# One table of a recommendation tower moved from one-hot lookup to gather, with low parts by whole tables and other paddings

**Profile.** How to read it: one execution, slowest core, us unless ns; L and a number is a source line. 1 busy time by engine, 2 the same in 40 slices (tenths; PEclk the granted TensorE clock), 3 DMA queues, 4 the chain that set the end, 5 groups by cost and what they waited for, 6 DMA issues and landing times.

```text
span 109.9 us, 2648 instructions
## 1 busy us (share of the span) xinstructions
PE 103.5 (94%) x1063; PEld 91.6 (83%) x1063; DVE 77.3 (70%) x179; ACT 58.0 (53%) x138; POOL 65.5 (60%) x68
## 2 busy tenths in 40 slices
PE   6879999949999999999999999999999899999992
PEld 6537888828888888899999999999989798999970
DVE  4299999999999999999916903965089421893121
ACT  0894747999429539152416853844065621663110
POOL 3787777877777777887877777777777100000000
PEclk9995899999999999999999999999999999999999
DMA  2999999999999982111112122222122100000000
GB/s 42 242 248 232 253 259 276 270 246 258 258 227 332 331 231 64 40 51 42 33 46 54 49 54 48 63 57 52 49 54 66 30 6 0 6 0 0 0 0 1
DMA packets 6576, 12.55 MB, mean 114 GB/s; under 512 B 2819, under 2 KB 3831, under 8 KB 6437
## 3 DMA queue, kind: packets, MB, share of 16 engines
q1 hardware_dynamic: 4314, 8.12, 29.1%
q0 software_dynamic: 1920, 3.94, 13.8%
q10 hardware_dynamic: 330, 0.34, 0.9%
HBM read 12.39 MB, written 0.00 MB: 113 GB/s over the span
## 4 chain that ended last, share of the span: by engine, by line
PE 73%; DVE 18%; ACT 4%; ACTq 2%; issue 1%; DVEq 0%
PE ps_big L358 20%; PE ps_big L427 14%; PE ps_m L451 13%; DVE one_hot L554 11%; PE ps_m L464 6%; DVE lo L563 6%; PE ps_t L405 5%; PE ps_m L378 5%; PE ps_big L378 4%; PE ps_m L449 4%; ACTq L268 1%; ACT L723 1%; PE ps_t L476 1%; PE ps_m L476 1%; ACT table_mem L253 1%
## 5 line engine op out<-in xcount | busy, mean ns | idle before, releaser
L315 POOL DMA_INDIRECT vecs<-in_tbl,idx x60 | 64.7, 1078 | 19.2 <-issue 18.0
L554 DVE TENSOR_SCALAR one_hot<-ids_b,row_no 125x1024 fp32r<-125x1024 int16 (+1 forms) x62 | 35.7, 621 | 2.1 <-ACT ids_b L723 2.1
L358 PE MATMUL ps_big<-one_hot,hi 125*128 125x512 f32 x64 | 25.3, 395 | 1.5 <-DVE lo L563 1.5
L358 PE MATMUL ps_big<-one_hot,lo 125*128 125x512 f32 x64 | 25.0, 390 | 0.0
L246 DVE COPY table_mem<-ps_big 30x128 f32<-30x128 f32 x32 | 9.0, 282 | 12.0 <-PE ps_big L427 11.4
L692 ACT CAST hi<-table_mem 125x512 fp32r<-125x512 f32 (+1 forms) x20 | 11.5, 642 | 11.1 <-PE ps_big L358 6.5
L451 PE MATMUL ps_m<-table_mem 128*128 128x128 f32 x128 | 16.9, 275 | 0.0
L427 PEld LDWEIGHTS ps_big<-xT 128*64 128x64 f32 x512 | 15.3, 138 | 0.7 <-issue 0.3
L427 PE MATMUL ps_big<-xT 128*64 128x54 f32 x512 | 15.8, 220 | 0.0
L563 DVE TENSOR_TENSOR lo<-table_mem,hi 125x512 fp32r<-125x512 f32 (+1 forms) x22 | 15.6, 710 | 0.0
L451 PEld LDWEIGHTS ps_m<-table_mem 128*128 128x128 f32 x128 | 15.6, 192 | 0.0
(11 more groups left out here) (62 smaller groups left out, 112.1 us busy)
## 6 DMA issues: line engine op xcount, KB each, us to landing
table_mem<-in_tbl SPq DMA_DIRECT2D x8, 448.0 KB
table_mem<-in_tbl SPq DMA_DIRECT2D x2, 560.0 KB
table_mem<-in_w_pairs SPq DMA_DIRECT2D x1, 1024.0 KB, 15.2
vecs<-in_tbl,idx POOLq DMA_INDIRECT x60, 2.9
table_mem<-in_W_top SPq DMA_DIRECT2D x2, 256.0 KB, 11.1
table_mem<-in_W_top SPq DMA_DIRECT2D x1, 512.0 KB, 13.9
table_mem<-in_tbl SPq DMA_DIRECT2D x8, 52.0 KB
dense_s<-in_dense SPq DMA_DIRECT2D x1, 256.0 KB, 7.9
```

The source lines that it names most:

```text
L315: nc.gpsimd.indirect_dma_start(vecs[:, t % 2, COLD.index(f), :], None, tables[f], bass.IndirectOffsetOnAxis(ap=idx[:, t, f:f + 1].bitcast( ...
L358: last = nc.tensor.matmul(ps_big[:, 2 * (p % 2) + i, :], part_of(part, p, i, c), hot[:, i, :], start=(c == 0 and part is hi), stop=(c == P ...
L554: nc.vector.tensor_scalar(dst, src, row, None, ALU.is_equal).then_inc(one_hot_ready, 1)
```

**Starting point.**

- median of 3 runs: 111.87 us (111.84 to 113.25)
- the profiled execution, its time: 111.85 us
- its span: 109.9 us
- TensorE matmul busy: 103.5 us (94%)
- VectorE busy: 77.3 us (70%)
- ScalarE busy: 58.0 us (53%)
- GpSimd busy: 65.5 us (60%)
- granted TensorE clock, 5 to 10 us and 10 to 15 us: 0.81 and 0.84
- granted TensorE clock, from 15 us on: 1.00

**Computes.**

```python
e = jnp.stack([tbl_0[ids[:, 0]], ..., tbl_25[ids[:, 25]]], axis=1)
all_vecs = jnp.concatenate([dense_proj[:, None, :], e], axis=1)      # 512 x 27 x 128
interactions = jnp.einsum('bnd,bmd->bnm', all_vecs, all_vecs)
z = jnp.concatenate([dense_proj, interactions[:, rows, cols]], axis=1)   # rows < cols: 351 pairs
h = jnp.concatenate([z, r_dense_proj], axis=1)                        # 607
h = jnp.maximum(h @ W_top1 + b_top1, 0.0)                             # 512
h = jnp.maximum(h @ W_top2 + b_top2, 0.0)                             # 256
y = h @ W_top3                                                        # 1
```

**Change tried.** Table 5 leaves the last hot group and becomes a gathered field, so that all four units have four fields, and the dense vector takes another slot. Low parts are made by one instruction for each table, no longer two. VectorE builds the ten one-hots of the first table in a row, then takes its low part; TensorE does all products with the high part, then all with the low part. The first table comes in three pieces on other queues. ScalarE writes the zero padding of xT, four small DMAs write that of gram from zero rows of the weights. TensorE gets five matmuls without a use of their result ahead of the dot products of tile 1. On ScalarE the copy of unit 12 stands before the last copies of tile 2.

```diff
--- before.py
+++ after.py
@@ -5,12 +5,12 @@
 P = 128
 SLOTS = 30
 
-HOT_GROUPS = [[1], [0, 9], [12, 16], [17, 19], [22, 25], [4, 5]]
+HOT_GROUPS = [[1], [0, 9], [12, 16], [17, 19], [22, 25], [4]]
 HOT_SLOTS = [29, 20, 10, 22, 24, 26]
 SLOT_COPIES = {29: 0, 20: 1, 10: 28}
-UNITS = [[2, 3, 6, 7], [8, 10, 11, 13], [14, 15, 18, 20], [21, 23, 24]]
+UNITS = [[2, 3, 5, 6], [7, 8, 10, 11], [13, 14, 15, 18], [20, 21, 23, 24]]
 UNIT_SLOTS = [2, 6, 12, 16]
-DENSE_SLOT = 19
+DENSE_SLOT = 27
 
 QUAD = 32
 CHUNKS = 4
@@ -83,7 +83,7 @@
         BUILT_TO.append(sum(PC[:p + 1]))
 
     LAST = NG - 1
-    PIECES = [(0, 2), (2, 5), (5, 8), (8, 10)]
+    PIECES = [(0, 2), (2, 5), (5, 10)]
     assert PC[0] == PIECES[-1][1]
     HALF = B // 2
     assert PC[LAST] % 2 == 0 and HOT_SLOTS[LAST] not in SLOT_COPIES
@@ -268,21 +268,21 @@
                 queue.dma_start(raw[0][a:e, 0, first:end], rows[a:e, first:end]).then_inc(first_in[piece], 16)
 
         def hi_done(j, half):
-            return 2 * j + half + 1 + (len(PIECES) - 2) if j > 0 else (2, 4)[half]
+            return len(PIECES) + 2 * (j - 1) + half + 1
 
         block = ctx.enter_context(nc.Block())
 
         @block.sync
         def _(sp):
             sp.dma_start(idx[:, 0, :], ids[:, 0, :]).then_inc(idx_first, 16)
+            load_first(sp, 0)
             load_first(sp, 1)
-            load_first(sp, 3)
             sp.dma_start(idx[:, 1:, :], ids[:, 1:, :]).then_inc(idx_rest, 16)
             load_tables(sp, 1)
             sp.dma_start(dense_s[:, :, :], dense[:, :, :]).then_inc(dense_in, 16)
             for p in range(2, NG):
                 load_tables(sp, p)
-            sp.wait_ge(lo_ready, 2 * TABLES_TO[2])
+            sp.wait_ge(lo_ready, TABLES_TO[2])
             sp.dma_start(w1d[:, 0, :], w1[0:D, :]).then_inc(w1_in, 16)
             sp.dma_start(w1d[:, 1, :], w1[D + PAIRS:D + PAIRS + D, :]).then_inc(w1_in, 16)
             sp.dma_start(w1p[:, :, :], w1_pairs).then_inc(w1_in, 16)
@@ -291,6 +291,11 @@
                 sp.dma_start(b2s[:, :], b2.rearrange("(c p) -> p c", p=P)).then_inc(bias_in, 16)
                 sp.dma_start(w2s[:, :, :], w2.rearrange("(c p) n -> p c n", p=P)).then_inc(w2_in, 16)
                 sp.dma_start(w3s[:, :], w3.rearrange("(c p) o -> p (c o)", p=P)).then_inc(w2_in, 16)
+            sp.wait_ge(lo_ready, TABLES_TO[3])
+            for g in range(4):
+                rows = slice(QUAD * g + SLOTS, QUAD * g + QUAD)
+                sp.dma_start(gram[rows].rearrange("p r c b -> p r (c b)"), w1_pairs[rows, 0:2, :]
+                             ).then_inc(gram_zeroed, 16)
             sp.wait_ge(y_copied, TILES)
             sp.dma_start(y_out.rearrange("b o -> o b"), y_row[:, :]).then_inc(y_stored, 16)
             sp.wait_ge(y_stored, 16)
@@ -328,19 +333,19 @@
                     nc.tensor.matmul(ps_ids[j % AT_ONCE][0:RP, :], pick[:, j:j + 1].to_broadcast([RP, RP]), ids_r[:, :],
                                      start=True, stop=True).then_inc(ids_spread, 1)
 
-            def look_up_first(part, half):
+            def look_up_first(part):
                 n = PC[0]
-                for c in range(half * n // 2, half * n // 2 + n // 2):
+                for c in range(n):
                     if part is hi:
                         pe.wait_ge(one_hot_ready, c + 1)
                         pe.wait_ge(hi_ready, [i for i, (a, e) in enumerate(PIECES) if a <= c][-1] + 1)
-                    elif c == half * n // 2:
-                        pe.wait_ge(lo_ready, half + 1)
+                    elif c == 0:
+                        pe.wait_ge(lo_ready, 1)
                     last = nc.tensor.matmul(ps_big[:, 0, :], part_of(part, 0, 0, c), one_hot[:, c // 2, c % 2, :],
                                             start=(part is hi and c == 0), stop=(part is lo and c == n - 1))
                     if part is lo and c % 2 == 1 and c < n - 1:
                         last.then_inc(one_hot_used, 1)
-                if part is lo and half == 1:
+                if part is lo:
                     last.then_inc(group_sums, 1)
 
             def look_up(p):
@@ -351,7 +356,7 @@
                     pe.wait_ge(one_hot_ready, BUILT_TO[p - 1] + c + 1)
                     if c == 0:
                         pe.wait_ge(hi_ready, hi_done(TABLES_TO[p] - 1, 1))
-                        pe.wait_ge(lo_ready, 2 * TABLES_TO[p])
+                        pe.wait_ge(lo_ready, TABLES_TO[p])
                     hot = one_hot[:, (SLOT_AT[p] + c) % RING]
                     for i in range(len(HOT_GROUPS[p])):
                         for part in (hi, lo):
@@ -366,7 +371,7 @@
                 if half == 0:
                     pe.wait_ge(group_moved, LAST - 1)
                     pe.wait_ge(hi_ready, hi_done(NT - 1, 1))
-                    pe.wait_ge(lo_ready, 2 * NT)
+                    pe.wait_ge(lo_ready, NT)
                 n = PC[LAST]
                 for c in range(n):
                     built = half * n + c
@@ -478,18 +483,17 @@
                 last.then_inc(y_sums, 1)
 
             def stay_warm(where, n):
+                if where is ps_t[1]:
+                    pe.wait_ge(xT_act, moved_by_act(NU * 2))
                 for i in range(n):
                     nc.tensor.matmul(where[:, i % 2, :], still[:], still[:], start=True, stop=True)
 
             pe.wait_ge(still_ready, 1)
             stay_warm(ps_big[:, 0, :].rearrange("p (a b) -> p a b", b=P), 4)
             spread_ids(0, 5)
-            look_up_first(hi, 0)
-            look_up_first(lo, 0)
-            spread_ids(5, 8)
-            look_up_first(hi, 1)
-            spread_ids(8, NT)
-            look_up_first(lo, 1)
+            look_up_first(hi)
+            spread_ids(5, NT)
+            look_up_first(lo)
             pe.wait_ge(ident_ready, 1)
             transpose_dense()
             for p in range(1, LAST):
@@ -502,6 +506,7 @@
             dot_products(0)
             look_up_half(1)
             transpose_unit(8)
+            stay_warm(ps_t[1], 5)
             dot_products(1)
             layer1(0)
             transpose_unit(9)
@@ -553,15 +558,13 @@
                         dst, src = half_slot(c)[:, 0:two], src[:, :, at]
                 nc.vector.tensor_scalar(dst, src, row, None, ALU.is_equal).then_inc(one_hot_ready, 1)
 
-            def take_lo(p, i, half):
+            def take_lo(p, i):
                 j = TABLES_TO[p] - len(HOT_GROUPS[p]) + i
-                n = PC[p] // 2
-                cs = slice(half * n, half * n + n)
-                dve.wait_ge(hi_ready, hi_done(j, half))
-                if p == 2 and i == half == 0:
+                dve.wait_ge(hi_ready, hi_done(j, 1) if p > 0 else len(PIECES))
+                if p == 2 and i == 0:
                     dve.wait_ge(group_sums, 1)
-                nc.vector.tensor_tensor(part_all(lo, p, i)[:, cs], raw[p][:, i, cs],
-                                        part_all(hi, p, i)[:, cs].bitcast(fp32), ALU.subtract).then_inc(lo_ready, 1)
+                nc.vector.tensor_tensor(part_all(lo, p, i), raw[p][:, i], part_all(hi, p, i).bitcast(fp32),
+                                        ALU.subtract).then_inc(lo_ready, 1)
 
             def take_unit(s):
                 dve.wait_ge(transposed, s + 1)
@@ -606,29 +609,17 @@
             dve.wait_ge(row_no_ready, 1)
 
             for c in range(PC[0]):
-                if c in (4, 8):
-                    take_lo(0, 0, c // 8)
                 build(0, c)
-            for c in range(PC[1]):
-                if c < 4:
-                    take_lo(1, c // 2, c % 2)
-                build(1, c)
-            nc.vector.memset(xT[:, :, SLOTS:], 0.0).then_inc(xT_padded, 1)
-            for p in range(2, NG):
-                build(p, 0)
-                for c in range(1, 2 * PC[p] if p == LAST else PC[p]):
-                    if c <= 2 * len(HOT_GROUPS[p]):
-                        take_lo(p, (c - 1) // 2, (c - 1) % 2)
-                    if p == LAST and c == PC[p] - 2:
-                        nc.vector.memset(gram[:], 0.0).then_inc(gram_zeroed, 1)
-                    if p == LAST and c == PC[p]:
-                        dve.wait_ge(w1_in, 48)
-                        nc.vector.tensor_tensor(w1d[:, 0, :], w1d[:, 0, :], w1d[:, 1, :], ALU.add
-                                                ).then_inc(w1d_added, 1)
+            take_lo(0, 0)
+            for p in range(1, NG):
+                for c in range(2 * PC[p] if p == LAST else PC[p]):
+                    if c in (1, 3)[:len(HOT_GROUPS[p])]:
+                        take_lo(p, c // 2)
                     build(p, c)
-
+            dve.wait_ge(w1_in, 48)
+            nc.vector.tensor_tensor(w1d[:, 0, :], w1d[:, 0, :], w1d[:, 1, :], ALU.add).then_inc(w1d_added, 1)
             dve.wait_ge(bias_in, 32)
-            dve.wait_ge(gram_zeroed, 1)
+            dve.wait_ge(gram_zeroed, 64)
             take_main(0, 0, LEFT)
             take_main(0, 0, RIGHT)
             take_main(0, 1, LEFT)
@@ -751,15 +742,16 @@
```

(13 more changed lines are left out.)

**Outcome.** Slower: a run takes 2.6% more time than it did.

The kernel after takes 115.42 us in the median of 4 runs (114.49 to 116.43), beside 111.88 us before: the ratio is 1.026, with a 95% interval from 1.015 to 1.037, taken from the means and without the slowest run after. It is slower; whether by more than 2%, the interval leaves open. The profiled execution after is that slowest run: 116.43 us, 1.0 us above the median, at a span of 114.6 us, so its single times stand a little high.

A forecast was written before the change was run, and what follows sets the result against it. GpSimd's 64 gathers were taken to bound the end: dot products 3 start at 92.4 us, 20.9 us more give span 113.3, profiled time 115.3, plus 0.6 for the clock makes 115.9 us, range 113.0 to 118.3.

The forecast's parts named there:

- the chain of gathers on GpSimd: GpSimd: gathers issued without a stop, 1.25 us each when late, decide the end; table 5 makes 64 instead of 60.
- Only just in time: End of the gathers before the change: the 60th lands at 87.1 us, last transposes of the chain run from 87.14.
- TensorE's saved work: TensorE, last group: half the matmuls go, 2.4 us, but this ends in a wait for the last unit of gathers.
- The last gather: GpSimd, 64th gather: four more put its start at 89.64 us, 88.5 after 1.1 given back; it lands at 91.0.
- what the gathers get back from VectorE's lighter last group: GpSimd beside VectorE's last builds: seven gathers took 12.4 us instead of 8.8; 1.1 of these 3.6 us come back.
- The fall of the clock: TensorE, starved for several us before dot products 3: its granted clock may fall, 0.6 us on average.
- Dot products of tile 3: TensorE after the last transposes and layer 2: start at 92.4 us instead of 88.98, then 20.9 us to the end.
- Its chance of 0.78 for a loss of over 2%: Whole kernel: slower by over 2% 0.78, within 2% 0.16, faster by over 2% 0.06.
- The strongest way to the other side: All 3.6 us of the disturbed gathers come back and the clock holds: 112.8 us, no measurable change; within 2% had 0.16.

**Why the prediction was right, and where two of its terms missed.**

The forecast was 115.9 us with a range from 113.0 to 118.3, slower than before; the kernel took 115.42 us, against 111.88.

**The main cause is the chain of gathers on GpSimd.** The prediction said that 64 gathers instead of 60 set the end, since GpSimd issues them without a stop, one each 1.25 us in the late part, and the last unit was only just in time before. The runs show it, but for the last point. With the four gathers of table 5 left out and all else of the change kept, the kernel took 108.49 us: the four gathers, with what hangs on them, cost 6.9 us. With the move of table 5 alone, done in the kernel before, it took 115.72 us: the move makes the whole loss. In the profile after, TensorE waits 6.2 us for gathers, 4.3 of them for the last unit.

"Only just in time" was read too tightly. Before, the seven transposes that start at 87.14 us are four of the unit before the last and then three of the last one, and the chain shows a copy of ScalarE ahead of them, not a gather:

```profile
86.41 0.60 ACT xT L236
87.00 0.14 issue
```

The last unit landed at 87.1 us and was needed about half a microsecond later (an estimate: 87.14 plus four sevenths of 0.95 is 87.7). The forecast's sum starts from the landing and does not suffer by it.

**TensorE's saved work did end in that wait,** as forecast. Its matmul busy time fell from 103.5 to 101.8 us, slow clock included, while the span grew from 109.9 to 114.6 us. What the whole change would save without the four gathers can be read from the run that leaves them out: 111.88 - 108.49 = 3.4 us. How much of that is due to ten tables and how much to the other parts was not tried.

**The last gather was put too late.** The prediction let it start at 88.5 us and land at 91.0. It started at 87.01 and landed at 89.56. The mis-sized term is what the gathers get back from VectorE's lighter last group: it was put at 1.1 us, and the 60th gather started 2.6 us earlier (82.00 instead of 84.64), 2.9 us earlier with the move alone (81.72). The seven gathers beside VectorE's builds of that group, the 30th to the 36th, gave back nearly all: from the start of the 30th to that of the 37th it was 8.9 us (44.35 to 53.23) instead of 12.4 (43.53 to 55.91). The 29th took 1.0 us of this away again: it needed 2.03 us where before it needed 1.02, and it ran beside VectorE's subtraction of a whole low part; that this held it was not tried. Here are the 29th gather before, then the subtraction after:

```profile
42.20 1.02 POOL L315 DMA_INDIRECT vecs<-in_tbl,idx  x1 [0.30 <-issue]
```

```profile
41.75 1.47 DVE L566 TENSOR_TENSOR lo<-table_mem,hi 125x1280 fp32r<-125x1280 f32 x1
```

**The fall of the clock was put too low.** It was given 0.6 us on average. After the wait of 4.3 us TensorE ran at a granted clock of 0.50, and in the profiled execution the transposes took 1.11 us where 0.44 is normal, layer 2 1.71 instead of 0.89 and the dot products 5.18 instead of 3.87: 0.67 + 0.82 + 1.31 = 2.8 us. In the trace of the move alone the same three took 1.12, 1.71 and 4.46 us, 2.1 us too long. That this is the clock was tried: with matmuls on zeros in the waits the clock stayed at 1.00, the dot products took 3.87 us, and the time fell by 1.8 us to 113.64 us, though the added matmuls themselves held TensorE back by about 1.0 us. The Trainium skill, "TensorE: Matmul & The Clock Gate", section "HAM oscillation — how this bites in real kernels", follows a matmul kernel whose TensorE starts cold again after each wait for a DMA; the trace here agrees, with a granted clock of 0.50 after the wait for a gather.

**The two errors met in one number.** Dot products of tile 3 were forecast to start at 92.4 us, and in the chain they start at 92.42 us: 1.5 us of earlier gathers against 1.4 us of slower transposes and layer 2 (1.11 + 1.71 us, against 0.54 + 0.89 in the sum). So the forecast of the time came out near partly by luck, because two terms missed in opposite directions. Its chance of 0.78 for a loss of over 2% is not settled: the interval is 1.5% to 3.7%.

**The strongest way to the other side,** that all 3.6 us of disturbed gathers come back and the clock holds, came true in its first half, for 2.6 us of them in the end, and not in its second. With the clock held by added matmuls the kernel was still 1.4% slower than before.

**The other parts of the change** (whole low parts, the first one-hots in a row, paddings elsewhere) do not show in the time here, where the gathers set it: 115.42 us with them, 115.72 us without. What they do while table 5 is still looked up by one-hots stays open: the kernel with eleven such tables and all other parts of the change ran between 110.46 and 118.68 us.

**What to carry to other kernels.**

Before work is moved from one engine to another, count the fixed price of each of the new engine's instructions to the end: an engine at 60% busy can already be full, when 0.30 us of every 1.25 us are spent between its instructions and its work ends before the kernel does. If its last result was used within half a microsecond of its landing, as here, nearly all the time of further instructions goes into the kernel's time: here four gathers took 5.0 us more. And an engine that starves for several microseconds can pay twice: the wait of 4.3 us here was followed by work at half the clock.

**What the runs showed of the hardware that was not expected.**

A gather seems to be held up by VectorE for far longer than one instruction, and the form of VectorE's instruction matters. One-hots of 125 x 512 for two tables at once, two strips of 256 samples, go with such holds. Three gathers ended 0.12 to 0.13 us after a row of such builds: with eleven tables and all other parts of the change one took 5.64 us (48.20 to 53.84) beside 17 builds that ended at 53.72; with two other operations of VectorE put back among the builds of that kernel one took 2.47 us (51.52 to 53.99) beside ten that ended at 53.86; and in the kernel before one took 2.47 us (53.13 to 55.60) beside ten that ended at 55.48:

```profile
51.44 4.04 DVE L554 TENSOR_SCALAR one_hot<-ids_b,row_no 125x512 fp32r<-125x512 int16 x10
```

Beside one-hots of 125 x 256 for one table, in the kernel after, gathers took 0.95 to 1.05 us, and before, beside most of the one-hots of 125 x 1024, 1.02 us:

```profile
43.15 4.11 DVE L559 TENSOR_SCALAR one_hot<-ids_b,row_no 125x256 fp32r<-125x256 int16 x13
```

With those two operations among the builds, and the four DMAs that zero gram left out, the times of eleven tables lay 2.3 us apart in ten runs, instead of 8.2 in four. The trace with the gather of 5.64 us is that of the slowest of the four; the others were not traced.

The Trainium skill, "SBUF — State Buffer", section "Who interferes with whom", says that VectorE and GpSimd share a pair of ports and that, when an instruction of VectorE in a two-port mode meets one of GpSimd, the one that issues first has the pair for its whole instruction and the other fully blocks. The held gathers agree with such a block, but here it outlasted single instructions: the 17 builds took about 0.40 us each (6.81 us in all) and the gather beside them 5.64 us. Those of 0.95 to 1.05 us beside other builds show that not every build has this effect. Which mode the builds ran in, and why one gather waits through a row of them where the next, in the same kind of row, does not, no run here shows.
